# Loads of the stacked rows in DMAs of whole rows and in another order; mask copies per head

## The chip, the cores and the metric

The kernel runs as one program on 8 cores of one Trainium2 chip. A core has TensorE (PE, with its weight loads as PEld), VectorE (DVE), ScalarE (ACT), GpSimd (POOL) and the queues that issue DMAs: here SP's and ScalarE's. The metric is device time in microseconds of the slowest core. Times in traces count from the start of the span.

## The reference, cut to what matters

The input x has 4 sequences of 1024 tokens with 128 channels. The reference adds two layers to it, each on a layernorm of its input and with a layernorm of its output:

```python
x = x + _layernorm(_L0_attn_ref(_layernorm(x), w_attn, b_attn, w_proj, b_proj, w_assign))
x = x + _layernorm(_L0_ffn_ref(_layernorm(x), ...))
```

The first layer is an attention with 16 heads of 8 channels. The tokens are cut into 64 clusters of 16 tokens. A cluster's key and value are means of its tokens' keys and values, weighted by a softmax over `einsum(x_r, w_assign)`, the logits. Each group of 32 tokens attends to itself (causally) and to the clusters of earlier groups, in one softmax. Queries and keys go through a rotary table. The second layer is a full attention with 16 heads, followed by a layer of 8 experts of which each token uses the best two.

## The kernel before, in words

Each core computes 512 tokens. It holds all 1024 tokens of its sequence for keys and values in the first stages. The stages run one after the other in one program: `prepare1`, `attend1`, `prepare2`, `attend2`, `route`, `experts`. Each stage has a function for each engine, and the engines run their own lists of instructions in order, held together by semaphores. Nothing is reordered by a compiler: what stands ahead in an engine's list is issued first.

`prepare1` normalizes x, transposes it (L443), projects it to q and k in two halves of 512 tokens (L447, L448), and computes the logits. One small transpose (L450) turns the logits for the softmax; it stands behind the projections of both halves, and VectorE waits for it at L395 before it goes on. The matmuls that give scores run in bf16 and need about fp32 accuracy, so q and k are split into PARTS = 3 bf16 parts (`Qp`, `Kp`), on ScalarE and VectorE in turn. The parts are stored to scratch tensors in HBM: those of half 0 by SP (`store(sp, 0)`, L264 and L266), those of the cluster keys by ScalarE (L309), and those of half 1 by ScalarE (`store(act, 1)`), which then makes its copies of masks.

`attend1` needs, for each head, a stack of rows on the partitions: 64 rows of a mask product, then six products of parts (`PAIRS`) with 8 rows each, in all 48 rows (partitions 64 to 111), then 3 rows for the maxima. `Qst` holds the queries' side and `Kst` the keys' side, with the 64 cluster keys behind the 1024 keys of a head. The stacks are filled by DMAs from the scratch tensors. `STACK` names them as (first product, products): 3, 2 and 1 products. The queries' source of a DMA is one part, repeated in an outermost dimension of step 0 and count 3, 2 or 1; the keys' source is the first 3, 2 or 1 parts, which lie behind each other. The 16 heads are 4 groups (HG) of 4 heads (J).

SP's list in `attend1` is: Q of group 0, K of group 0, the wait for the stored cluster parts, the clusters' rows of all groups, Q of groups 1 to 3, K of groups 1 to 3. Then for each unit it waits for the transposed maxima (`mt`) and writes them as rows (L612). Behind the first of these it waits for ScalarE's stores and loads Q of half 1, behind the second K of half 1. A unit is one group for one half: units 0 to 3 are the groups with half 0, units 4 to 7 with half 1.

TensorE's list is written out ahead by `order()`: the score pieces of units 0 and 1 (four of a unit, L655 and L657, whose maxima VectorE takes at L724), with the transpose of unit 0's maxima ("turn", L665) behind its fourth piece, then chunks (L678, L683), whose exponentials ScalarE takes (L763), products with the values (L695, L700), and further pieces between them. A unit's first piece waits for its Q and K rows, for the clusters, the maxima rows' first content and the masks. Behind a unit's last piece VectorE splits the maxima into three parts (L733 to L736), and the turn of that unit waits for this split.

The 64 mask rows come once from HBM, for one head, and are copied to the others: by ScalarE for group 0 and the keys and queries of group 1 (L270, L274), by GpSimd for groups 2 and 3 (L326, L327) and for the queries of half 1 (L330), four heads in one instruction. Behind its copies GpSimd clears `Q2` for the second attention (L333).

Of the kernel before, what the change touches and what calls it, by code (L numbers as in the profile page):

```python
# [14 lines left out]
P = 128  # L15
B, T, C = 4, 1024, 128
CORES = 8
OWN = B * T // CORES
H, D = 16, 8
HG, J = 4, 4  # L20
# [7 lines left out]
TK = T + NCL  # L28
# [203 lines left out]
def prepare1(A, v):  # L232
# [44 lines left out]
    def scalar(act):  # L277
# [32 lines left out]
        store(act, 1)  # L310
        copy_query_masks(act, 1)
        copy_key_masks(act, 1)

    def gpsimd(pool):

        chain = Chain(pool, S["const"])
        chain(pool.memset(v.Vst[:, :, :, D:HW], 0.0))
        chain(pool.memset(v.Vcl[:, :, :], 0.0))
        chain(pool.memset(v.Vst[:, :, :, D:D + 1], 1.0))
        chain(pool.memset(v.Vcl[0:64, :, D:D + 1], 1.0))  # L320
        chain(pool.memset(v.Vcl[64:P, :, HW + D:HW + D + 1], 1.0))

        pool.wait_ge(S["values"], 1)
        pool.wait_ge(v.mask_loaded, 48)
        for g in (2, 3):
            pool.tensor_copy(v.Qst[0:MASKS, 0, g], over(v.Qst[0:MASKS, 0, 0, 0, :], J))  # L326
            pool.tensor_copy(v.Kst[0:MASKS, g].bitcast(fp32), over(v.Kst[0:MASKS, 0, 0, :].bitcast(fp32), J))                .then_inc(v.masked, 1)  # L327
        for g in range(HG):
            first = 0 if g else 1
            pool.tensor_copy(v.Qst[0:MASKS, 1, g, first:J], over(v.Qst[0:MASKS, 1, 0, 0, :], J - first)).then_inc(v.masked, 1)  # L330
        pool.wait_ge(v.masked, 2 + HG)
        for rows in (slice(HW, 2 * HW), slice(3 * HW, P)):
            chain(pool.memset(v.Q2[rows].bitcast(fp32), 0.0))  # L333
# [104 lines left out]
    def tensor(pe):  # L438
        pe.wait_ge(S["ident"], 16)
        for n in range(2):  # L440
# [3 lines left out]
            last.then_inc(S["turned"], 1)  # L444
            pe.wait_ge(S["w1"], 16)
# [3 lines left out]
        pe.wait_ge(S["lg"], 1)  # L449
        pe.transpose(v.ps[0:NT, 0, 0:P], v.lg[:, :], v.ident[:, :]).then_inc(S["lgT"], 1)  # L450
# [20 lines left out]
STACK = ((0, 3), (3, 2), (5, 1))  # L471


def load_queries(eng, v, h, gs, sem):

    for a, (row, n) in enumerate(STACK):
        src = v.q1_dram[h, a, :, gs.start * J:gs.stop * J, :].rearrange("d j n -> d (j n)")
        eng.dma_start(v.Qst[MASKS + row * D:MASKS + (row + n) * D, h, gs].rearrange("p g j n -> p (g j n)"), over(src, n, 0)).then_inc(sem, 16)


def load_keys(eng, v, h, gs, sem):

    for row, n in STACK:
        src = v.k1_dram[h, 0:n, :, gs.start * J:gs.stop * J, :].rearrange("a d j n -> (a d) j n")
        eng.dma_start(v.Kst[MASKS + row * D:MASKS + (row + n) * D, gs, :, h * 512:h * 512 + 512].rearrange("p g j n -> p (g j) n"),
                      src).then_inc(sem, 16)


def load_clusters(eng, v):

    for row, n in STACK:
        eng.dma_start(v.Kst[MASKS + row * D:MASKS + (row + n) * D, :, :, T:TK].rearrange("p g j n -> p (g j) n"),
                      v.c1_dram[0:n].rearrange("a d h n -> (a d) h n")).then_inc(v.c_loaded, 16)
# [39 lines left out]
def attend1(A, v):  # L533
# [65 lines left out]
    def sync(sp):  # L599
# [33 lines left out]
    def tensor(pe):  # L633
        n1 = n2 = turned = overs = 0
        for kind, u, k in STEPS:
            g, h = place(u)
            Q, K = v.Qst[0:MAX1, h, g], v.Kst[0:MAX1, g]
            if kind == "piece":
                if k == 0:
                    pe.wait_ge(v.q_loaded[2 if h else min(g, 1)], 16 * PARTS)  # L640
                    pe.wait_ge(v.k_loaded[2 if h else min(g, 1)], 16 * PARTS)
                    pe.wait_ge(v.c_loaded, 16 * PARTS)
# [813 lines left out]
```

## Time and profile before

| | before |
|---|---|
| median of 3 runs | 349.88 us (346.52 to 353.55) |
| the profiled execution | 346.57 us |
| its span, slowest core (core 3) | 344.8 us |
| spans of the 8 cores | 339.6 to 344.8 us |
| TensorE, matmul | 238.2 us busy (69%) |
| VectorE | 196.8 us busy (57%) |
| ScalarE | 158.6 us busy (46%) |
| GpSimd | 40.4 us busy (12%) |
| share of the chain that ended last | PE 56%, DVE 21%, DMA 9%, ACT 7% |

The profile is of one execution. Busy shares are averages over stages that have different limits, so the chain of waits, which goes back from the last instruction to what released it, is the part to read first. The granted clock is TensorE's, as a share of 2.4 GHz: 1.00 is that level and 0.50 is 1.2 GHz. `SPq` and `ACTq` are the issues of DMAs; in the chain a row with `DMA` is the time from an issue to the release of the one who waited. A row `issue` is time for which the profile shows no releaser.

### The profile page before, as it was taken

The page shows a single profiled execution, that of the slowest core. Times are in us where ns is not written, and L with a number is a line of the kernel's source. Part 1 is how long each engine was busy: PE and PEld are TensorE (multiplying, and loading weights), DVE is VectorE, ACT ScalarE, POOL GpSimd, SP SyncE. Part 2 cuts the span into 40 slices and gives each one's busy share as a digit, 9 for nine tenths or more (in the row PEclk, how much of TensorE's full clock was granted, in tenths as well). Part 3 has the DMA queues.
Part 4 walks back from the last instruction along what each step waited for, and adds up shares of the span by engine and source line. Part 5 has one row for each costly group of instructions (what it writes and reads, how often), then busy time and mean ns, then how long its engine had stood idle before and what let it go on. Part 6 is the DMA issues. An engine that isn't in the chain of part 4 may idle for free.

```text
span 344.8 us, 6084 instructions; the slowest of 8 cores (339.6 to 344.8 us)
## 1 busy us (share of the span) xinstructions
PE 238.2 (69%) x2407; PEld 140.3 (41%) x2407; DVE 196.8 (57%) x444; ACT 158.6 (46%) x274; POOL 40.4 (12%) x67
## 2 busy tenths in 40 slices
PE   1860306959998726305688767778878589999992
PEld 0350204635654413201345443233324337667772
DVE  4574445845781196608967698888580316432237
ACT  2562200614666513400434657778879435443341
POOL 4004960000000160300110000000010000000000
PEclk9995555876999985855555899999999969999998
DMA  6335531522200000649087000000000000000001
GB/s 169 61 90 143 83 78 61 89 27 67 66 4 3 0 1 2 238 117 189 5 244 247 4 0 5 2 0 3 3 3 2 0 2 0 1 2 0 2 0 30
DMA packets 17641, 17.63 MB, mean 51 GB/s; under 512 B 4919, under 2 KB 13687, under 8 KB 17511
## 3 DMA queue, kind: packets, MB, share of 16 engines
q1 hardware_dynamic: 16317, 16.41, 19.1%
q10 hardware_dynamic: 1296, 0.84, 0.9%
q8 instruction: 19, 0.31, 0.4%
q14 instruction: 9, 0.07, 0.1%
HBM read 12.85 MB, written 4.24 MB: 50 GB/s over the span
## 4 chain that ended last, share of the span: by engine, by line
PE 56%; DVE 21%; DMA 9%; ACT 7%; issue 4%; SPq 3%; ACTq 0%; DVEq 0%
DVE Mhalf L971 10%; PE ps L942 10%; PE ps L1263 9%; PE ps L1287 7%; DMA Kst<-k_parts 5%; PE ps L927 4%; PE ps L905 4%; PE ps L700 3%; ACT work L1028 3%; PE ps L683 2%; PE ps L655 2%; PE ps L695 2%; PE ps L678 2%; DMA ident<-in_c_ident 1%; DVE Mneg L724 1%
## 5 line engine op out<-in xcount | busy, mean ns | idle before, releaser
L1028 ACT ACTIVATE work<-ps 128x512 f32<-128x512 f32 x128 | 69.5, 594 | 50.3 <-PE ps L927 49.6
L971 DVE TENSOR_REDUCE Mhalf<-ps 128x2 f32<-128x1024 f32 x64 | 75.9, 1221 | 28.5 <-PE ps L905 28.2
L763 ACT ACTIVATE work<-ps 128x512 f32<-128x512 f32 x48 | 28.0, 598 | 47.3 <-PE ps L678 28.0
L724 DVE TENSOR_REDUCE Mneg<-ps 128x4 f32<-128x768 f32 x32 | 30.2, 957 | 28.6 <-PE ps L657 28.0
L905 PE MATMUL ps<-Qst,Q 51*128 51x512 bf16 x128 | 28.5, 468 | 25.8 <-DMA Qst<-k_parts 14.6
L942 PE MATMUL ps<-work,Vst 128*32 128x128 f32 (+1 forms) x704 | 37.8, 352 | 0.2 <-ACT work L1028 0.2
L655 PE MATMUL ps<-Kst,Qst 115*128 115x128 bf16 x128 | 19.5, 257 | 23.5 <-issue 15.7
L1303 ACT ACTIVATE work<-ps,b1T 128x512 f32<-128x512 f32 x32 | 21.6, 687 | 30.0 <-PE ps L1263 29.3
L1263 PE MATMUL ps<-hT,W 128*128 128x512 f32 x64 | 31.8, 644 | 1.0 <-ACT hT L1218 1.0
L927 PE MATMUL ps<-Q,Qst 51*128 51x128 bf16 (+1 forms) x352 | 27.5, 265 | 7.1 <-ACT work L1028 6.8
L1287 PEld LDWEIGHTS ps<-W,work 128*128 128x128 f32 x256 | 29.7, 192 | 3.3 <-issue 3.1
L1287 PE MATMUL ps<-W,work 128*128 128x128 f32 x256 | 29.7, 275 | 0.0
L1362 DVE SCALAR_TENSOR_TENSOR Z<-ps,EW,Z 128x128 f32<-128x128 f32 x32 | 9.2, 344 | 29.3 <-PE ps L1287 29.2
L655 PEld LDWEIGHTS ps<-Kst,Qst 115*128 115x128 bf16 x128 | 14.7, 120 | 27.3 <-issue 24.8
L942 PEld LDWEIGHTS ps<-work,Vst 128*32 128x32 f32 x704 | 20.4, 120 | 10.0 <-issue 4.8
L927 PEld LDWEIGHTS ps<-Q,Qst 51*128 51x128 bf16 x352 | 14.4, 104 | 21.1 <-ACT work L1028 13.5
L905 PEld LDWEIGHTS ps<-Qst,Q 51*128 51x128 bf16 x128 | 6.1, 97 | 40.9 <-DMA Qst<-k_parts 14.8
L657 PE MATMUL ps<-Kst,Qst 115*128 115x64 bf16 x128 | 18.7, 226 | 0.0
L1263 PEld LDWEIGHTS ps<-hT,W 128*128 128x128 f32 x64 | 12.6, 208 | 14.3 <-issue 14.3
L1118 POOL MEMSET Qst<- 32x4096 f32 x2 | 7.0, 3504 | 70.5 <-DVE XN L751 70.4
L700 PE MATMUL ps<-work,Vst 128*32 128x128 f32 x256 | 14.3, 302 | 0.1
L1014 POOL CAST Mpart<-Mneg 128x4 bf16<-128x4 f32 (+1 forms) x11 | 2.1, 188 | 103.7 <-DVE Mneg L978 103.7
(200 smaller groups left out, 295.9 us busy)
## 6 DMA issues: line engine op xcount, KB each, us to landing
W<-in_W SPq DMA_DIRECT2D x1, 2048.0 KB, 11.9
Qst<-k_parts SPq DMA_DIRECT2D x8, 192.0 KB, 3.5
k_parts<-work SPq DMA_DIRECT2D x1, 768.0 KB, 3.7
X<-in_x SPq DMA_DIRECT2D x2, 256.0 KB, 4.4
was<-in_w_assign SPq DMA_DIRECT2D x1, 512.0 KB, 7.4
q_parts<-work SPq DMA_DIRECT2D x4, 128.0 KB, 2.4
b2b<-in_b SPq DMA_DIRECT2D x1, 512.0 KB, 4.8
k_parts<-work SPq DMA_DIRECT2D x1, 512.0 KB, 3.2
```

What stands on the lines that cost most here:

```text
L655: pe.matmul(banks[:, j // 2, at:at + P], Q[:, j, q0:q0 + P], K[:, j, k0:k0 + P], start=True, stop=True)
L700: last = pe.matmul(v.ps[HW * j:HW * j + HW, 6, t * P:t * P + P], v.Vst[:, h * 4 + t, g * J + j, :], p[:, j * P:j * P + P], start=False, st ...
L724: dve.tensor_reduce(v.Mneg[s][:, :].rearrange("p (j t) -> p j t", j=J)[:, :, k], banks[:, :, 0:2 * (P + NCL)].rearrange("p a (j n) -> p a ...
L763: act.activation(v.ring[n % RING][:, :], v.ps[:, 4 + n % 2, :], ACT.Exp, scale=SCALE)\
L905: last = pe.matmul(banks[:, i, :], Q[rows, jp, t * P:t * P + P], K[rows, jp, half * 512:half * 512 + 512], start=True, stop=True)
L927: last = pe.matmul(v.ps[:, 4 + (n2 + i) % BANKS, a * nq:a * nq + nq], K[rows, jp, (kt + a) * P:(kt + a) * P + P], Q[rows, jp, :], start=Tr ...
L942: last = pe.matmul(v.ps[HW * j:HW * j + HW, 7, 0:nq], v.Vst[:, kt, g * J + j, :], p[:, a * nq:a * nq + nq], start=kt == 0, stop=kt == NT - 1)
L971: dve.tensor_reduce(highest, banks, AX.X, ALU.max, negate=True).then_inc(S["slot_free"], 1)
L1028: act.activation(v.ring[n % RING][:, :], v.ps[:, 4 + n % BANKS, :], ACT.Exp, scale=SCALE)\
L1263: pe.matmul(v.ps[:, f, :], v.W1[:, e, f * P:f * P + P], v.hT[:, 0:OWN], start=True, stop=True)\
L1287: last = pe.matmul(v.ps[:, out_bank(e, t), t * C:t * C + C], v.hid[e % 2 * FC + f][:, t * P:t * P + P], v.W2[:, e, f, :], start=f == 0, st ...
L1303: act.activation(v.hid[e % 2 * FC + f][:, :], v.ps[:, f, :], ACT.Relu, bias=v.b1T[:, e, f:f + 1])\
```

## The change

Five edits. The order of some lists changes, the number and form of the loads of `Qst`, and the form of GpSimd's copies.

```diff
 # ScalarE, prepare1
-        store(act, 1)
         copy_query_masks(act, 1)
         copy_key_masks(act, 1)
+        store(act, 1)
 # GpSimd, prepare1
         for g in (2, 3):
-            pool.tensor_copy(v.Qst[0:MASKS, 0, g], over(v.Qst[0:MASKS, 0, 0, 0, :], J))
-            pool.tensor_copy(v.Kst[0:MASKS, g].bitcast(fp32), over(v.Kst[0:MASKS, 0, 0, :].bitcast(fp32), J)).then_inc(v.masked, 1)
+            for j in range(J):
+                pool.tensor_copy(v.Qst[0:MASKS, 0, g, j], v.Qst[0:MASKS, 0, 0, 0, :])
+                last = pool.tensor_copy(v.Kst[0:MASKS, g, j].bitcast(fp32), v.Kst[0:MASKS, 0, 0, :].bitcast(fp32))
+            last.then_inc(v.masked, 1)
         for g in range(HG):
-            first = 0 if g else 1
-            pool.tensor_copy(v.Qst[0:MASKS, 1, g, first:J], over(v.Qst[0:MASKS, 1, 0, 0, :], J - first)).then_inc(v.masked, 1)
+            for j in range(0 if g else 1, J):
+                last = pool.tensor_copy(v.Qst[0:MASKS, 1, g, j], v.Qst[0:MASKS, 1, 0, 0, :])
+            last.then_inc(v.masked, 1)
 # TensorE, prepare1, in the loop over the halves n
             last.then_inc(S["turned"], 1)
+            if n:
+                pe.wait_ge(S["lg"], 1)
+                pe.transpose(v.ps[0:NT, 0, 0:P], v.lg[:, :], v.ident[:, :]).then_inc(S["lgT"], 1)
             pe.wait_ge(S["w1"], 16)
             ...
-        pe.wait_ge(S["lg"], 1)
-        pe.transpose(v.ps[0:NT, 0, 0:P], v.lg[:, :], v.ident[:, :]).then_inc(S["lgT"], 1)
 # loads of the stacks
-STACK = ((0, 3), (3, 2), (5, 1))
+Q_STACK = ((0, 0, 1), (1, 0, 1), (2, 0, 2), (4, 1, 2))
+K_STACK = ((0, 0, 3), (3, 0, 2), (5, 0, 1))
 def load_queries(eng, v, h, gs, sem):
-    for a, (row, n) in enumerate(STACK):
-        src = v.q1_dram[h, a, :, gs.start * J:gs.stop * J, :].rearrange("d j n -> d (j n)")
-        eng.dma_start(v.Qst[MASKS + row * D:MASKS + (row + n) * D, h, gs].rearrange("p g j n -> p (g j n)"), over(src, n, 0)).then_inc(sem, 16)
+    for row, a, n in Q_STACK:
+        src = v.q1_dram[h, a:a + n, :, gs.start * J:gs.stop * J, :].rearrange("a d j n -> (a d) (j n)")
+        eng.dma_start(v.Qst[stacked_rows(row, n), h, gs].rearrange("p g j n -> p (g j n)"), src).then_inc(sem, 16)
 # SP, attend1
         load_keys(sp, v, 0, slice(0, 1), v.k_loaded[0])
+        load_queries(sp, v, 0, slice(1, HG), v.q_loaded[1])
         sp.wait_ge(v.c_stored, 16 * PARTS)
         load_clusters(sp, v)
-        load_queries(sp, v, 0, slice(1, HG), v.q_loaded[1])
         load_keys(sp, v, 0, slice(1, HG), v.k_loaded[1])
```

`stacked_rows(row, n)` is the slice of partitions `MASKS + row * D` to `MASKS + (row + n) * D`. The entries of the new tables are (first product, first part, products). The DMAs of K and of the clusters keep their form (24, 16 and 8 rows). Those of Q become four, of 8, 8, 16 and 16 rows, with a source that names each row once. TensorE's waits for loads count four DMAs for Q.

## Rows read from the trace of the kernel before

**Rows 1.** Chain of waits of core 3, 25 to 75 us: start us, us, what.

```profile
28.03 4.70 DMA c_parts<-work
...
38.03 16.10 DMA Kst<-k_parts
54.22 0.27 PE ps L655
...
70.53 3.60 issue
```

**Rows 2.** Timeline of core 3, SP's queue and the first score matmul.

```profile
24.56 2.08 SPq L478 DMA_DIRECT2D Qst<-q_parts  x3
...
32.75 2.21 SPq L492 DMA_DIRECT2D Kst<-c_parts  x3
...
35.01 1.95 SPq L478 DMA_DIRECT2D Qst<-q_parts  x3
...
37.01 1.47 SPq L485 DMA_DIRECT2D Kst<-k_parts  x3
...
38.28 0.26 PE L655 MATMUL ps<-Kst,Qst 115*128 115x128 bf16 x1 [12.09 <-issue]
...
48.55 1.90 SPq L478 DMA_DIRECT2D Qst<-q_parts  x3
61.48 0.74 SPq L612 DMA_DIRECT2D Qst<-MT  x1
62.26 2.17 SPq L485 DMA_DIRECT2D Kst<-k_parts  x3
```

**Rows 3.** Chain of waits of core 3, the same matmul group in three units.

```profile
68.71 1.01 PE ps L695 x4
...
82.19 1.36 PE ps L695 x4
...
88.97 1.01 PE ps L695 x4
```

**Rows 4.** Windows: us, PE PEld DVE ACT POOL busy, clock, DMA share, GB/s.

```profile
30.00:33.50 3.50, 0.00 (x0) 0.00 (x0) 0.31 (x2) 1.02 (x1) 3.04 (x2) 0.50 0.78 228
34.50:38.00 3.50, 0.00 (x0) 0.00 (x0) 0.00 (x0) 1.80 (x1) 3.50 (x2) 0.50 0.21 37
...
56.00:62.00 6.00, 5.74 (x55) 4.26 (x56) 5.81 (x12) 1.39 (x3) 0.00 (x0) 0.50 0.13 57
64.00:73.00 9.00, 6.52 (x94) 3.80 (x91) 5.41 (x13) 4.56 (x8) 0.00 (x0) 0.98 0.75 89
70.00:72.50 2.50, 0.53 (x7) 0.34 (x5) 0.84 (x4) 0.60 (x1) 0.00 (x0) 1.00 0.56 65
...
72.50:82.50 10.00, 8.37 (x83) 5.15 (x85) 3.70 (x5) 3.18 (x6) 0.00 (x0) 0.51 0.15 42
```

**Rows 5.** Timeline of core 3, the logits' transpose and who waits for it.

```profile
17.67 0.42 PE L450 MATMUL ps<-ident,lg 128*8 128x128 f32 x1
...
18.13 0.28 DVE L395 TENSOR_REDUCE sm<-ps 8x8 f32<-8x128 f32 x1 [4.08 <-PE ps L450]
```

**Rows 6.** Timeline of core 3, ScalarE: its last store and second mask copy.

```profile
31.84 0.59 ACTq L266 DMA_DIRECT2D k_parts<-work  x1
...
34.30 2.00 ACT L274 ACTIVATE Kst<-Kst 64x2176 f32<-64x2176 f32 x1
```

**Rows 7.** Timeline of core 3, the split of unit 0 beside GpSimd.

```profile
43.21 1.80 DVE L734 TENSOR_TENSOR Mres<-Mneg,Mpart 128x16 f32<-128x16 f32 x1
45.04 1.83 DVE L735 CAST Mpart<-Mres 128x16 bf16<-128x16 f32 x1
...
45.04 3.65 POOL L333 MEMSET Q<- 32x2048 f32 x2
```

**Rows 8.** View of tile Qst: ns least/median/most, first and last start.

```profile
L330 POOL COPY Qst<-Qst x4: 1461/1887/1887, 38.0 to 43.1; 64x2048 bf16<-64x2048 bf16 x3, 64x1536 bf16<-64x1536 bf16 x1
```

**Rows 9.** Chain of waits of core 0, 57 to 65 us.

```profile
58.58 5.98 DMA Qst<-MT
```

More of the change, by code:

```diff
@@ L468, in prepare1, with stacked_rows @@
     return Stage(sync, scalar, gpsimd, vector, tensor)
-STACK = ((0, 3), (3, 2), (5, 1))
+Q_STACK = ((0, 0, 1), (1, 0, 1), (2, 0, 2), (4, 1, 2))
+K_STACK = ((0, 0, 3), (3, 0, 2), (5, 0, 1))
+def stacked_rows(row, n):
+    return slice(MASKS + row * D, MASKS + (row + n) * D)
 def load_queries(eng, v, h, gs, sem):
-    for a, (row, n) in enumerate(STACK):
-        src = v.q1_dram[h, a, :, gs.start * J:gs.stop * J, :].rearrange("d j n -> d (j n)")
-        eng.dma_start(v.Qst[MASKS + row * D:MASKS + (row + n) * D, h, gs].rearrange("p g j n -> p (g j n)"), over(src, n, 0)).then_inc(sem, 16)
+    for row, a, n in Q_STACK:
+        src = v.q1_dram[h, a:a + n, :, gs.start * J:gs.stop * J, :].rearrange("a d j n -> (a d) (j n)")
+        eng.dma_start(v.Qst[stacked_rows(row, n), h, gs].rearrange("p g j n -> p (g j n)"), src).then_inc(sem, 16)
 def load_keys(eng, v, h, gs, sem):
-    for row, n in STACK:
-        src = v.k1_dram[h, 0:n, :, gs.start * J:gs.stop * J, :].rearrange("a d j n -> (a d) j n")
-        eng.dma_start(v.Kst[MASKS + row * D:MASKS + (row + n) * D, gs, :, h * 512:h * 512 + 512].rearrange("p g j n -> p (g j) n"),
+    for row, a, n in K_STACK:
+        src = v.k1_dram[h, a:a + n, :, gs.start * J:gs.stop * J, :].rearrange("a d j n -> (a d) j n")
+        eng.dma_start(v.Kst[stacked_rows(row, n), gs, :, h * 512:h * 512 + 512].rearrange("p g j n -> p (g j) n"),
                       src).then_inc(sem, 16)
 def load_clusters(eng, v):
-    for row, n in STACK:
-        eng.dma_start(v.Kst[MASKS + row * D:MASKS + (row + n) * D, :, :, T:TK].rearrange("p g j n -> p (g j) n"),
-                      v.c1_dram[0:n].rearrange("a d h n -> (a d) h n")).then_inc(v.c_loaded, 16)
+    for row, a, n in K_STACK:
+        eng.dma_start(v.Kst[stacked_rows(row, n), :, :, T:TK].rearrange("p g j n -> p (g j) n"),
+                      v.c1_dram[a:a + n].rearrange("a d h n -> (a d) h n")).then_inc(v.c_loaded, 16)
 def store_part(eng, dram, side, a, src):
@@ L639, in tensor @@
                 if k == 0:
-                    pe.wait_ge(v.q_loaded[2 if h else min(g, 1)], 16 * PARTS)
-                    pe.wait_ge(v.k_loaded[2 if h else min(g, 1)], 16 * PARTS)
-                    pe.wait_ge(v.c_loaded, 16 * PARTS)
+                    pe.wait_ge(v.q_loaded[2 if h else min(g, 1)], 16 * len(Q_STACK))
+                    pe.wait_ge(v.k_loaded[2 if h else min(g, 1)], 16 * len(K_STACK))
+                    pe.wait_ge(v.c_loaded, 16 * len(K_STACK))
                     pe.wait_ge(v.maxima_set, 32)
```

1 line of the change is left out of this document (removed).

## The prediction

> **What bounds the kernel now.** I read the chain of waits of the slowest core first, from 25 to 120 us, since the change touches only the first third. Two waits on transfers stand in it. The stacked keys of groups 1 to 3 are the last thing that the second unit (u1) waits for: their last issue is at 38.03 and the first matmul of u1 follows at 54.22 [rows 1]. Later TensorE stands for 3.60 us from 70.53, called "issue", and what it waits for is the stacked keys of the second half, issued from 62.26 on [rows 1, 2]. The distance between the same matmul group of two units is 13.5 us across this stop (68.71 to 82.19) and 6.8 us in the next unit (82.19 to 88.97) [rows 3]. So the stop costs about 3.6 us of standing and 3 us of a clock that was at 0.51 (its level of 1.2 GHz) from 72.5 to 82.5, after 1.00 before it [rows 4].
>
> SP's timeline shows the order: Q of group 0, clusters from 32.75, then Q and K of groups 1 to 3 from 35.01 and 37.01, and the second half's Q at 48.55 [rows 2]. The windows show how fast such loads run. From 56 to 62 the second half's Q (768 KB) is the only traffic: 57 GB/s at a DMA share of 0.13, about 2 of 16 engines [rows 4]. Its first DMA has a repeated outermost dimension of 3, its second of 2. The second half's K, the same 768 KB in DMAs of 24, 16 and 8 rows, runs alone from 64 to 73: 89 GB/s at a share of 0.75, and in its tail (70 to 72.5) 65 GB/s at 0.56, about 9 engines [rows 4]. So many engines don't mean much rate for few rows.
>
> **The change part by part.**
> The transpose of the logits ahead. VectorE stood 4.08 us until TensorE's L450 at 17.67, which sits behind the projections of half 1 [rows 5]. Moved ahead, it can run at about 13.4, behind the four transposes of half 1 (an estimate: 4.3 us, the time of the projections and of the wait for them, before 17.67); it adds 0.42 us on TensorE where that waits for ScalarE anyway. What follows is held next by ScalarE's conversions, so I don't get 4 us: walking the order through with the measured durations, the last q and k parts of half 0 come 1.5 us and the clusters' parts 1.65 us earlier. SP's waits that ended at 24.56 and 32.75 [rows 2] then end at about 23.1 and 31.1. Bounds: 0 (another operand is late) and 2.2.
>
> Six loads instead of three, another order. Q of a group set is 4 DMAs instead of 3, at 0.69 us each (2.08 over 3 [rows 2]): +0.7 us of SP issue for each of three sets. SP's order becomes Q0 23.1 to 25.8, K0 (1.4) to 27.2, Q of groups 1 to 3 to 29.9 with no wait, the wait for clusters until 31.1, clusters (2.2) to 33.3, K1 (1.5) to 34.8. Before, Q1 and K1 were issued from 35.01 to 38.5 and ended at 54.1. Priced by [rows 4], Q1 (576 KB at 57 GB/s) took 10 us of that on its few engines, and K1 (576 KB at the K rate, 9 us for 768 KB) took 7. The two add up because they use the same rings in order; together 17, as seen.
>
> How fast is the new Q? No row shows it. The fast bound is 8 to 16 engines, each at the rate one has alone: 57 GB/s over 2.1 engines is 27 GB/s, so 576 KB on 8 engines take 2.7 us. The slow bound is the K rate, 7 us, since the new DMAs have 8 or 16 rows as K's tail has. I take 7, the nearest row by shape: the tail of 8-row DMAs ran at 65 GB/s with 9 engines, 7 GB/s each [rows 4]. By the Trainium skill, page "SBUF — State Buffer", section "Door 1: The DMA port swizzle", bandwidth follows the number of SBUF ports that the rows reach, at 27.2 GB/s for each four rows here; that speaks against this part of the change, as 8 rows would get about 54 GB/s on any number of engines, and the tail row agrees roughly. By the same skill's page "DMA: Bandwidth & Descriptors", section "Why a DMA increments its semaphore by 16 and not by 1", the outermost dimension sets the number of engines, so 3 would become 8; read alone it gives the fast bound and a gain of some 3 us more.
>
> The rings, then: Q0 24.6 to 26.9, K0 to 29.2, Q1 to 36.2, clusters (data in the 3.5 us from 34.5 at a share of 0.21 [rows 4]; I take 2) to 38.2, K1 7.0 more to 45.2. The point of the reorder is that Q1 now runs while SP waits for the clusters, where it cost nothing.
>
> Masks ahead of the stores on ScalarE. The two copies end at 36.3 [rows 6], 3.9 us in all. Put ahead, they run from 27.0 to 30.9 and push the end of the six stores' issue from 32.4 [rows 6] to 34.7. No one waits for them soon: SP asks for them after the first row transfer, 48.55 before and about 46.5 after. But their 768 KB, which moved at 228 GB/s with a share of 0.78 in 30 to 33.5 [rows 4] (3.4 us), now meet Q1, clusters and K1, which they did not meet before. Bounds 0 and 3.4 us on K1. I take 1, since half of them falls on engines 8 to 15 that have slack. K1 lands at 46.2.
>
> Is u1 then held by something else? The first unit starts when clusters land: 39.2 instead of 38.28 [rows 2]. Its pieces and the split's first operation took until 43.2, 4.9 us. Then L734 and L735, on 16 elements each, took 1.80 and 1.83 us, the first until GpSimd's last copy ended at 45.0, the second until its first memset did [rows 7]. With copies per head each such wait is at most 0.6, 1.4 for the rest of the split. So 39.2 + 4.9 + 1.4 + 0.3 for the transpose = 45.8, just before 46.2. u1 starts at 46.2: 8.0 us earlier.
>
> GpSimd's copies. L330 took 1461 ns for 1536 elements and 1887 ns for 2048 [rows 8]: 0.83 ns an element and 183 ns fixed. 23 copies of 512 at 0.61 and 8 of 544 at 0.64 are 19.1 us, against 14.9 for the eight copies of before (5 of 2048, 2 of 2176 and 1 of 1536). Those ended at 45.0, so they began near 30.4; the new ones start 1.65 earlier, at 28.8, and end at 47.9; the two memsets of 1.83 [rows 7] end at 51.6. All masks are there before use (unit 4 at 63). But u1's split, which was free before, now comes at 46.2 + 4.6 = 50.8, in the second memset: 0 to 3.6 us, 0.8 by this schedule. I take −0.5.
>
> The second half's loads. Q issues at 46.8 to 49.5 and its 768 KB take 9 instead of 13: until 58. The row transfer of u1 goes into the same rings behind them, as on core 0, where it took 5.98 us [rows 9]; it is issued at 54 (7.3 us after u1's start, as 61.48 is after 54.22) and lands at 58, while the first unit's chunks still run. K is issued at 54.8 to 57 (8.0 us after u1's start as before) and runs 58 to 67. It is needed 16.3 us after u1's start (70.53 less 54.22 [rows 1]), 62.5 to 63. So the second stop stays at about 4 us: −0.5. The clock of this stretch depends on how long TensorE stands; −2 to +2, I take 0.
>
> **Sum**: 8.0 − 0.5 − 0.5 = 7.0 us off, and what follows attention 1 shifts as a block. Against the profiled execution's own 346.57 us (span 344.8) that is 339.6. It lies at the low end of the runs shown (346.52 to 353.55, median 349.88), so I put the median 0.9 higher: 340.5.
>
> **The rivals.**
> A, fast rings (0.25): Q at 27 GB/s an engine. Clusters land at 36.6, K1 at 42.5; u1 starts at 43.0 by way of the first unit. 11.2 less 1.5 for the split, which then stands in the memsets: 336.9, median 338. For it: the 56 to 62 window [rows 4], each engine alone. Against it: the K loads.
> B, given back in the rings (0.20): stores cost their full 3.4 us, clusters 3.5. First unit at 42.5, K1 at 50; u1 starts near 50, and the second half's loads are crowded by another 1. 3 us gained: 343.5, median 344.5. For it: the reordered Q1 stands ahead of the clusters.
> C, nothing new in the rings (0.05): K1's 16.1 us are its own and Q1 has no part. Then only the earlier issue counts, 3.2 us: 343.4. Against it: K of the second half took 9 us for more bytes [rows 4].
> D, slower (0.05): clusters behind Q1. Q1 still at 57 GB/s takes 10, stores 3.4, clusters 3.5: from 29.2 that gives 46.1 for the clusters; the first unit ends at 52.5 and K1, at 9, at 55.1. The second half's loads follow 1 to 3 later. 348 to 350, median up to 351. It decides from the point at which Q1, stores and clusters take over 16 us together.
>
> **How the numbers follow.** Forecast 0.45, with its own range 337 to 343; the three costs inside it are the stores (0 to 3.4), the memsets (0 to 3.6) and the clock. The range 334 to 346.5 takes in A, B and C and leaves D and the far side of A out. A measurement of this kernel tells 2% (7 us) from no change. The forecast itself lies on that edge: 7.0 of 346.6 by its sum, 2.7% by the medians. So I count 0.7 of it as faster, and A whole: 0.57 faster. The rest of the forecast, B, C and most of D are within: 0.40. 0.03 is left for slower.
>
> **What would show it.** L450 before 14 and clusters' store some 1.6 earlier; the four Q DMAs ahead of the clusters and a DMA share over 0.5 while they run; first matmul at 37 to 40; u1's first matmul at 43 to 49 instead of 54.22; L734 of the first unit under 0.7 us and GpSimd's copies near 0.6; L733 or L735 of u1 stretched by a memset; a second stop of 3 to 5 us with the clock down behind it. It is wrong if K1 still lands 16 us behind its issue, if the first matmul comes after 42, or if the second stop goes or doubles.

## The result, and the profile after

The kernel before has a median of 346.69 us in 7 runs (346.46 to 353.55), the changed one 344.46 us in 7 (342.74 to 352.66). The ratio is 0.991 (0.989 to 0.994): about 3 us faster, inside the 2% that were called no change. The forecast was 340.5 us, a gain of 7.0 us against the profiled execution. The profiled execution after took 344.11 us against 346.57.

A single core is a poor guide here: the spans of the eight cores go from 335.4 to 342.3 us after, and from 339.6 to 344.8 before. So the table has means over the eight cores of each profiled execution, in us from the start of the span, read from the timelines. "Unit 0" and "unit 1" are their first score matmuls. "Rows u0" is the issue of unit 0's maxima rows, right behind which SP issues Q of the second half. "Chunk u1" is the first of unit 1's chunk matmuls (L688 after, L678 before), which needs its maxima rows. "Unit 4" is the first score matmul of the second half. The ratios in this text and the last column, the mean span over all executions with their number in brackets, go by the chip's faster state alone, since in the slower one the cores of a die are granted a lower clock and take some per cent longer. Executions of one kernel differ in their mean span by up to 3.7 us (f1: 335.2 to 338.9), so a small difference between two rows of single executions tells nothing, and where "span" and the last column differ, the last column is the better number.

```
kernel                        unit 0  rows u0  unit 1  chunk u1  unit 4  end of att. 1  span   all
before                         34.9    44.9     52.1     64.1     72.0      116.1      341.5  341.6 (64)
after                          37.6    47.7     47.4     62.5     71.0      113.0      338.2  338.5 (4)
e4 after, repeated Q           43.5    50.7     50.4     72.1     78.8      120.5      345.8  345.6 (2)
h1 before, only the new Q      33.5    43.5     47.0     59.1     66.5      110.2      335.4  335.9 (2)
e3 clusters first              34.4    48.1     47.9     62.8     71.1      113.2      338.2  339.1 (7)
e1 whole copies                38.8    46.4     46.2     61.0     69.6      112.1      336.8  337.8 (2)
h4 clusters first and whole    33.2    43.4     46.3     57.6     66.0      109.6      335.4  335.2 (5)
e9 logits late                 40.6    50.2     49.9     65.4     73.9      116.0      341.2  340.6 (5)
e10 stores first               38.9    48.2     47.9     63.6     72.2      114.3      338.9  339.1 (8)
e2 masks on ScalarE            38.8    44.8     45.2     59.3     67.6      111.1      336.5  335.9 (4)
f1 e2 and clusters first       33.7    41.8     47.9     59.5     67.3      110.9      336.7  336.8 (9)
f2 f1, K later                 33.7    41.6     48.5     59.9     72.7      116.5      340.5  340.5 (1)
f3 f1, K earlier               34.3    41.9     49.0     66.2     72.5      113.9      339.6  339.4 (9)
f4 f1, rows by GpSimd          34.5    42.9     49.6     65.0     71.8      114.9      340.4  341.1 (6)
g1 f1, one load of 48 rows     34.1    42.0     42.1     54.0     58.7      101.1      326.2  324.8 (3)
g2 g1, Q first                 38.8    44.8     44.6     56.1     60.9      102.8      327.5  327.7 (4)
h2 g1, K in three DMAs         32.1    40.1     42.0     54.2     61.6      105.1      329.7  330.1 (2)
h3 g1, copies per head         32.7    48.2     47.9     59.6     64.3      105.6      331.9  332.0 (2)
```

From the end of the first attention to the end of the span it is 225.4 us before and 225.2 after (means of 224.1 to 226.3 in all kernels). So what follows does shift as a block, and every gain or loss is made in the first third. Unit 1 gained 4.7 us, its chunks only 1.6, unit 4 only 1.0, the end of the first attention 3.1. Unit 0 and its rows came 2.7 to 2.8 us later than before.

The page after (its lines on the span, the busy time and the chain; the core is core 2):

```profile
span 342.3 us, 6110 instructions; the slowest of 8 cores (335.4 to 342.3 us)
...
PE 238.4 (70%) x2407; PEld 141.6 (41%) x2407; DVE 198.4 (58%) x444; ACT 158.6 (46%) x274; POOL 43.5 (13%) x90
...
PE 55%; DVE 24%; ACT 8%; issue 6%; DMA 5%; SPq 1%; ACTq 1%; DVEq 0%
```

The busy time of the engines hardly changed; DMA's share of the chain fell from 9% to 5%, and VectorE's rose from 21% to 24%. The chain of waits after, core 2, start and us:

```profile
40.49 3.69 DVE Mpart L743
...
44.41 1.63 DVE Mpart L745
...
46.60 0.27 PE ps L665
...
53.86 7.12 DMA Qst<-MT
...
61.02 0.41 PE ps L688 x2
...
67.18 2.58 issue
69.76 0.27 PE ps L665
```

The transfer of the keys, 16.10 us of the chain before [rows 1], has left it. In its place stands VectorE's split of the maxima (L743, L745). Further on two waits follow each other: unit 1's maxima rows took 7.12 us from issue to landing (7.12 to 9.04 on all eight cores; 5.98 on core 0 before [rows 9]), and then the stop before the second half, 2.58 us here and 1.44 to 3.07 on all cores, 3.60 before [rows 1]. SP's queue and the windows of core 2 (us, busy PE, PEld, DVE, ACT, POOL, clock, DMA share, GB/s):

```profile
23.80 1.79 SPq L488 DMA_DIRECT2D Qst<-q_parts  x4
...
31.22 2.31 SPq L502 DMA_DIRECT2D Kst<-c_parts  x3
...
33.57 1.29 SPq L495 DMA_DIRECT2D Kst<-k_parts  x3
47.71 1.60 SPq L488 DMA_DIRECT2D Qst<-q_parts  x4
53.86 0.77 SPq L622 DMA_DIRECT2D Qst<-MT  x1
54.67 2.16 SPq L495 DMA_DIRECT2D Kst<-k_parts  x3
```

```profile
35.00:40.00 5.00, 3.08 (x32) 2.47 (x32) 3.19 (x4) 0.00 (x0) 5.00 (x10) 0.50 0.65 114
40.00:47.00 7.00, 0.70 (x7) 0.54 (x8) 6.31 (x6) 0.00 (x0) 6.88 (x10) 0.50 0.00 0
48.00:57.50 9.50, 8.90 (x87) 5.93 (x87) 8.44 (x18) 2.99 (x5) 0.00 (x0) 0.60 0.75 91
57.00:68.50 11.50, 7.85 (x89) 4.36 (x85) 5.20 (x11) 4.53 (x8) 0.00 (x0) 0.85 0.75 70
```

Between 40 and 47 nothing is transferred: the keys of groups 1 to 3 had landed by 40, and unit 1 began at 46.6 because of the split. It is so on all eight cores: the last bytes of these keys came at 40.0 to 43.8 us (mean 41.8), the split ended at 45.9 to 48.3 (mean 47.0), and unit 1 began 0.4 us behind it. The first cast of the split took 0.17 to 4.97 us (mean 2.7); on core 1, where it took 0.17, unit 0 itself had begun last, at 41.5. The queries of the second half ran from 48 to 57.5 at a share of 0.75, where the old form had 57 GB/s at 0.13 [rows 4]. The 91 GB/s of that window hold some other transfers too: 0.86 MB, of which the queries are 0.79.

### The profile page after: what moved, and what is told of

It is laid out like the page before. It is cut to its first block, busy times and chain, and to the rows that moved or that the text cites. A ratio compares the mean times of both kernels' runs of the same rounds, so it can differ in the third digit from the quotient of the medians.

```text
span 342.3 us, 6110 instructions; the slowest of 8 cores (335.4 to 342.3 us)
## 1 busy us (share of the span) xinstructions
PE 238.4 (70%) x2407; PEld 141.6 (41%) x2407; DVE 198.4 (58%) x444; ACT 158.6 (46%) x274; POOL 43.5 (13%) x90
## 4 chain that ended last, share of the span: by engine, by line
PE 55%; DVE 24%; ACT 8%; issue 6%; DMA 5%; SPq 1%; ACTq 1%; DVEq 0%
DVE Mhalf L981 10%; PE ps L952 10%; PE ps L1273 9%; PE ps L1297 7%; PE ps L937 4%; PE ps L915 4%; PE ps L710 3%; ACT work L1038 3%; DVE Mneg L734 2%; PE ps L665 2%; PE ps L693 2%; DMA Qst<-MT 2%; PE ps L705 2%; PE ps L688 2%; PE ps L720 1%
## 5 line engine op out<-in xcount | busy, mean ns | idle before, releaser
L1273 PE MATMUL ps<-hT,W 128*128 128x512 f32 x64 | 31.1, 631 | 1.0 <-ACT hT L1228 1.0
```

Source lines behind the costliest of these rows:

```text
L1273: pe.matmul(v.ps[:, f, :], v.W1[:, e, f * P:f * P + P], v.hT[:, 0:OWN], start=True, stop=True)\
```

## The experiments

**e1: GpSimd's copies whole again.** Edit of after, for both loops of GpSimd:

```diff
-            for j in range(0 if g else 1, J):
-                last = pool.tensor_copy(v.Qst[0:MASKS, 1, g, j], v.Qst[0:MASKS, 1, 0, 0, :])
+            pool.tensor_copy(v.Qst[0:MASKS, 1, g, first:J], over(v.Qst[0:MASKS, 1, 0, 0, :], J - first)).then_inc(v.masked, 1)
```

> The changed kernel with GpSimd's mask copies as before, four heads in one instruction. Theory A: the second unit starts at 46.6 us on core 2 because the first cast of the split (40.49, 3.68 us) got nowhere while GpSimd's short copies followed each other without a gap, until the last ended at 44.1. With long copies they end near 41.1 (26.6 + 14.5), so the first cast waits under 1 us, the second one memset at most (1.8), and the second unit starts at 43 to 44.5 on most cores, 2 to 3.5 earlier; the whole is 1 to 3 us faster than the changed kernel (about 340 to 342 against 343). Theory B: the second unit waits for the stacked keys' transfers, which land just before 46; then it starts at 46 to 47 again and the time is the same within 1 us.

Ratio to before 0.989 (0.987 to 0.992); unit 1 at 46.2 instead of 47.4, and a mean span of 336.8 instead of 338.2 in the profiled executions, 337.8 instead of 338.5 in all. Neither theory had this: the gain at unit 1 is 1.2 us, not 2 to 3.5, and at the end it is not told from nothing. Unit 0 came at 38.8 here, 1.2 us later than after, near the end of the copies. The timelines of VectorE and GpSimd, first after, core 2, then e1, core 2:

```profile
40.49 3.68 DVE L743 CAST Mpart<-Mneg 128x16 bf16<-128x16 f32 x1
44.20 0.17 DVE L744 TENSOR_TENSOR Mres<-Mneg,Mpart 128x16 f32<-128x16 f32 x1
44.41 1.61 DVE L745 CAST Mpart<-Mres 128x16 bf16<-128x16 f32 x1
...
35.73 8.40 POOL L332 COPY Qst<-Qst 64x512 bf16<-64x512 bf16 x15
44.20 3.65 POOL L336 MEMSET Q<- 32x2048 f32 x2
```

```profile
42.75 0.24 DVE L740 CAST Mpart<-Mneg 128x16 bf16<-128x16 f32 x1
...
35.98 6.97 POOL L330 COPY Qst<-Qst 64x1536 bf16<-64x1536 bf16 x4
43.01 3.66 POOL L333 MEMSET Q<- 32x2048 f32 x2
```

The cast of 16 elements stood until the fifteenth short copy was done at 44.13, though a copy ended every 0.56 us. It was not let in between them. A second thing counts beside this: all short copies together took 17.5 us of this core (26.62 to 44.13), the whole ones 14.5 (28.42 to 42.95).

**e2: the second half's masks by ScalarE.** GpSimd makes its copies for groups 2 and 3 and no others; ScalarE makes the rest behind its stores.

```diff
         store(act, 1)
+        act.wait_ge(v.masked, 2)
+        for g in range(HG):
+            first = 0 if g else 1
+            act.activation(v.Qst[0:MASKS, 1, g, first:J], over(v.Qst[0:MASKS, 1, 0, 0, :], J - first), ACT.Copy).then_inc(v.masked, 1)
```

> The changed kernel with the mask copies of half 1 taken from GpSimd and given to ScalarE, four heads in one instruction, behind its stores (ScalarE has nothing to do from 29 to 50 us). GpSimd's last copy then ends at 35.8 and its memsets at 39.5, before the first split at 40.5. Theory A (VectorE's split was held by GpSimd): the four operations take 0.8 us, the second unit starts at 41.5 to 43 (46.6 to 48.7 before), 4.5 to 5.5 earlier, and the whole is 3 to 5 us faster than the changed kernel, if the stacked keys of half 1 come as much earlier. Theory B (transfers hold the second unit): start at 45 to 47, less than 1 us faster.

0.987 (0.981 to 0.993). Unit 1 at 45.2, later than the 41.5 to 43 of theory A. The first cast took 0.17 us on all eight cores. With the split free, the first unit itself is the bound on three cores (unit 1 starts 0.3 to 0.4 us behind the split on cores 1, 4 and 5), and it waits for the clusters; on the others, core 2 among them, the keys come last. Chain of core 2, the store of the clusters' parts and the keys of groups 1 to 3:

```profile
27.78 8.41 DMA c_parts<-work
...
39.52 7.65 DMA Kst<-k_parts
```

The clusters' store took 8.41 us behind the queries' load (4.70 in [rows 1]), and the keys only 7.65 instead of 16.10: Q1 has indeed moved ahead of K1 in the rings, as the prediction had it, and the clusters paid.

**e3: clusters ahead of the first head groups' queries.**

```diff
-        load_queries(sp, v, 0, slice(1, HG), v.q_loaded[1])
         sp.wait_ge(v.c_stored, 16 * PARTS)
         load_clusters(sp, v)
+        load_queries(sp, v, 0, slice(1, HG), v.q_loaded[1])
```

> The changed kernel with SP's order as before: clusters ahead of Q of groups 1 to 3; all else as changed. Theory A: clusters land near 34.5, the first unit starts 1 to 4 us earlier than with the change (35.8 to 41.5 there), K of groups 1 to 3 lands near 42, but the split is still held until the last short copy ends at 44, so the second unit starts at 46 to 47.5 as with the change, and the time is the same within 1 us: the new order is worth nothing as long as GpSimd holds the split. Theory of the prediction: the order is what took Q off the path; without it the second unit starts 5 us or more later, at 51, and the time is 3 us or more longer.

0.995 (0.992 to 0.997). Unit 0 comes 3.2 us earlier (34.4), unit 1 at 47.9, the span stays at 338.2 (339.1 in all executions). The order does move the keys: their last bytes come at 45.7 us (mean of the cores) here and at 41.8 after. But the split ends at 47.4 here and at 47.0 after, and covers both; its first cast took 5.55 to 7.59 us here. Undone alone, the order that the prediction called the point of the reorder is worth 0.5 us at unit 1 and 0.6 at the end, neither told from nothing.

**e4: the repeated source of Q back, all else as after.**

```diff
-Q_STACK = ((0, 0, 1), (1, 0, 1), (2, 0, 2), (4, 1, 2))
+Q_STACK = ((0, 0, 3), (3, 1, 2), (5, 2, 1))
-    src = v.q1_dram[h, a:a + n, :, ...].rearrange("a d j n -> (a d) (j n)")
+    src = over(v.q1_dram[h, a, :, ...].rearrange("d j n -> d (j n)"), n, 0)
```

> The changed kernel with Q loaded in the three DMAs of before, whose source is one part repeated 3, 2 or 1 times in the outermost dimension; the order stays as changed. If few engines (about 2 of 16, 57 GB/s) are the price of that form, the 768 KB of half 1's Q take 13 to 14.5 us again instead of 4.5, the row transfer of the second unit lands behind them, at 62 to 64, and the third and later units start 1 to 3 us later; Q of groups 1 to 3 takes 9 us, from 25 to 34, and holds clusters and K behind it, so that the first unit starts at 38 to 42 and K lands at 44 to 47. Time 1 to 4 us longer than the changed kernel. If the form is worth nothing because the destination's few rows set the rate, all stays within 1 us.

1.012 (1.009 to 1.014): slower than before, and 7.1 us longer than after (345.6 against 338.5), where 1 to 4 were expected. The other four edits together cost some 4 us without this one (345.6 against 341.6). Chain of core 2, unit 1's maxima rows behind the second half's Q:

```profile
57.99 13.80 DMA Qst<-MT
```

**e9: the transpose of the logits back behind the projections. e10: ScalarE's stores ahead of its mask copies again.**

```diff
 # e9, TensorE
-            if n:
-                pe.wait_ge(S["lg"], 1)
-                pe.transpose(v.ps[0:NT, 0, 0:P], v.lg[:, :], v.ident[:, :]).then_inc(S["lgT"], 1)
 # e10, ScalarE
+        store(act, 1)
         copy_query_masks(act, 1)
         copy_key_masks(act, 1)
-        store(act, 1)
```

> The changed kernel with the logits' transpose back behind the projections of half 1. The prediction gave it 1.65 us on the clusters and GpSimd's start. Then everything before the second unit comes 1.5 to 2 us later here: GpSimd's copies end at 46 instead of 44.1, the second unit starts at 48.5 to 49.5 (47.4 mean), and the time is 1 to 2 us longer than the changed kernel. Rival: other waits cover it, and the time is the same within 0.5 us.

> The changed kernel with ScalarE's stores of half 1 ahead of its two mask copies, as before. The prediction had the order push the stores 2.3 us back. The trace of the change shows ScalarE's queue issuing stores while its copies run, so the order should be worth nothing: same within 0.5 us, second unit at 47 to 48. If the stores' bytes 1 to 2 us earlier matter for the clusters' loads, the first unit moves by 1 us, still hidden by the split.

e9: 0.996 (0.992 to 1.001), unit 1 2.5 us and the span 3.0 us later than after in the profiled executions, the span 2.1 us in all. e10: 0.992 (0.988 to 0.996), the same as after. Why the order on ScalarE costs nothing, its timeline after shows (core 2):

```profile
24.89 1.91 ACT L270 ACTIVATE Qst<-Qst 64x2048 bf16<-64x2048 bf16 x1 [2.46 <-issue]
...
24.94 0.55 ACTq L264 DMA_DIRECT2D q_parts<-work  x1
26.18 0.64 ACTq L264 DMA_DIRECT2D q_parts<-work  x1
...
26.70 2.00 ACT L274 ACTIVATE Kst<-Kst 64x2176 f32<-64x2176 f32 x1
```

The stores are issued while the copies ahead of them still run.

**f1 to f4: where the second half's time goes.** Base f1 is e2 with e3. f2 loads K of the second half one unit later, f3 right behind its Q, f4 lets GpSimd's queue issue the maxima rows.

```diff
 # f2
-            if u == 1:
+            if u == 2:
                 sp.wait_ge(v.k_stored[1], 16 * PARTS)
 # f3
-            if u == 1:
-                sp.wait_ge(v.k_stored[1], 16 * PARTS)
+                sp.wait_ge(v.k_stored[1], 16 * PARTS)   # behind load_queries(sp, v, 1, ...) of u == 0
 # f4: in a list of GpSimd, for each unit
+            pool.wait_ge(S["mt"], u + 1)
+            pool.dma_start(v.Qst[MAX0:MAX1, h, g].rearrange("p j (t q) -> p (j t) q", q=P), v.MT[u % SLOTS][0:PARTS * M, :])
```

> The changed kernel with half 1's mask copies on ScalarE and with SP's old order, clusters ahead of Q of groups 1 to 3. Theory A: with Q ahead, its bytes fill the rings in which the clusters' stores and loads also run, so the first unit starts 3 to 4 us late (36 to 42 against 33 to 35.5 with clusters first), and this was hidden only by the split. With the split free the second unit is held by K of groups 1 to 3: issued 3 us earlier here, it should start at 40 to 43 (45.2 mean with Q first), end attention 1 at 106 to 109 and take 337 to 339.5. Theory of the prediction: Q first takes Q off the path; then the second unit starts later here than with Q first, at 46 or more, and the time is not shorter.

> As f1_act_masks_clusters_first, with K of half 1 issued behind the rows of the third unit instead of the second's. It tells what holds the second unit's row transfer, 12 KB that took 6 to 8 us. If it is the 768 KB of K issued right behind it, the rows land 2 to 3 us after their issue here, and the third unit's are held instead; the stop before the fifth unit grows by 2 to 5 us. If it is something ahead of it in the queue, it takes 6 to 8 us again.

> As f1_act_masks_clusters_first, with K of half 1 issued right behind Q of half 1, ahead of the second unit's rows. Theory A (the second stop comes from K's late issue): K is issued 6 to 7 us earlier, the stop of 1 to 3 us before the fifth unit goes, and the clock stays up; the second unit's rows are issued while K runs and land at its end, 0 to 3 us later than in f1. Net 2 to 5 us faster than f1. Rival: the rows behind K cost as much as the stop did, and the time is the same within 1 us.

> As f1_act_masks_clusters_first, with all row transfers of attention 1 issued by GpSimd's queue instead of SP's; K of half 1 is issued by SP when the same maxima are ready. If the rows are held because they share SP's rings with the stack loads, the second unit's rows land 2 to 4 us after issue instead of 6 to 8, and the time falls by 1 to 3 us. If the engines or the destination are shared whatever the queue, they take 6 to 8 us again and the time is the same or 0.5 us longer, by the slower issue.

f1: 0.991 (0.986 to 0.995). Unit 1 came at 47.9 where theory A had 40 to 43. Against e2, with Q first and unit 1 at 45.2, this is the side of the prediction's theory: once the split is free, Q first is worth 2.7 us at unit 1. At the end it is 0.9 at most (335.9 against 336.8). f2, a single run: 345.55 us; chunk u1 comes no sooner (59.9 against 59.5), and the stop before unit 4 grows. f3: 0.995 (0.992 to 0.998); chunk u1 comes 6.7 us later. f4: 1.000 (0.995 to 1.004). f3 and f4 are slower than f1, which no theory had. In f4, SP issues Q of the second half at 41.32 (core 2), 0.7 us ahead of unit 0's rows, which in f1 lead it. The chains, f2 core 2, f3 core 1, f4 core 2:

```profile
64.83 8.00 issue
```

```profile
55.38 13.59 DMA Qst<-MT
```

```profile
42.06 17.53 DMA Qst<-MT
```

So the K load has no better place: later, unit 4 waits for it, and earlier, the 12 KB of unit 1's rows wait behind it for 13.59 us. A queue of another engine does not pass the loads either: on GpSimd's, behind this Q and the rest of K of groups 1 to 3, even unit 0's rows took 17.53 us. What has to go is the length of the loads.

**g1 and g2: one DMA of 48 rows.** The scratch tensors hold each product's part in the order of the stack (a part that stands in several products is stored as often), so that each load is one DMA of 48 rows. g1 stands on f1, g2 has Q of groups 1 to 3 ahead of the clusters as after.

```diff
-        v.q1_dram, v.k1_dram = (dram(f"{n}_parts1", [2, PARTS, D, H, 512]) for n in "qk")
+        v.q1_dram, v.k1_dram = (dram(f"{n}_parts1", [2, H * D, len(PAIRS), 512]) for n in "qk")
+STACK = slice(MASKS, MASKS + ROWS)
+def stack_rows(dram, gs):
+    return dram[gs.start * J * D:gs.stop * J * D].rearrange("(j d) i n -> (d i) j n", d=D)
 def load_queries(eng, v, h, gs, sem):
+    eng.dma_start(v.Qst[STACK, h, gs].rearrange("p g j n -> p (g j) n"), stack_rows(v.q1_dram[h], gs)).then_inc(sem, 16)
```

> As f1_act_masks_clusters_first, but the parts of q, k and clusters are stored in HBM six times over in the stack's order (a store names a part 1, 2 or 3 times), and each load is one DMA of 48 rows. Theory: the loads are slow because DMAs of 8, 16 and 24 rows put four rows on each of the first 8 engines and two or less on the rest, one after the other; 48 rows on 16 engines are 3 each. Then K of groups 1 to 3 lands 8 to 10 us after its issue (14 to 18 in f1), 768 KB of half 1 take 5 to 6 us each (9 to 11), the second unit starts at 40 to 43, the second stop goes, and the time is 333 to 337, 2 to 3% under the kernel before. The stores double to 1.5 MB a half, which costs 1 to 3 us at the first load. Rival: the rate is set by the few rows' side or by HBM and not by the spread; K takes 14 or more again and the doubled stores make it 2 to 4 us slower than f1.

> As g1_one_load_clusters_first, with Q of groups 1 to 3 ahead of the clusters, as in the change. If loads are short, the order matters less: within 1.5 us of g1. The clusters' store, which shares the rings with Q, should land 1 to 3 us later than in g1, and the first unit with it; K of groups 1 to 3 has less ahead of it and lands 1 to 3 us earlier.

g1: 0.949 (0.944 to 0.954), a median of 329.68 against 346.61 us and under the 333 to 337 expected. g2: 0.958 (0.955 to 0.961), 2.9 us longer than g1 (327.7 against 324.8). SP's queue and the windows of g1, core 4:

```profile
43.10 0.42 SPq L485 DMA_DIRECT2D Qst<-q_parts  x1
49.18 0.76 SPq L616 DMA_DIRECT2D Qst<-MT  x1
49.98 0.43 SPq L490 DMA_DIRECT2D Kst<-k_parts  x1
```

```profile
44.00:50.00 6.00, 5.82 (x58) 4.33 (x57) 5.81 (x11) 2.18 (x4) 0.00 (x0) 0.50 0.88 130
51.00:57.00 6.00, 6.00 (x86) 3.10 (x83) 3.68 (x9) 3.02 (x6) 0.00 (x0) 0.89 0.87 135
```

The same 768 KB take 6 us where the four DMAs of after took 9.5 and the three of K 11.5. Of this factor of 1.58, the share of engines at work is 1.17 (0.88 to 0.75), and the rest, about 1.35, the rate of a working one. The number of DMAs, their spread over the engines and the form of the source change together in g1, and which of them counts is not tested apart. The Trainium skill, page "SBUF — State Buffer", section "Door 1: The DMA port swizzle", has the bandwidth go by the ports that the rows of one transfer reach: two for 8 rows here, eight for these 48, and by its figures up to 218 GB/s. The trace agrees in the direction, 130 to 135 against 65 for a tail of 8 rows [rows 4], not in the size: by the same figures the tail would have 54.

**h1 to h4: the parts taken one at a time, from the other side.** h1 is the kernel before with the new form of Q alone. h2 is g1 with K in three DMAs of 24, 16 and 8 rows (its scores pair other products, so it stands for the time only). h3 is g1 with GpSimd's copies per head as in after. h4 is after with the clusters first and whole copies.

```diff
 # h1, on before
+Q_STACK = ((0, 0, 1), (1, 0, 1), (2, 0, 2), (4, 1, 2))
 # h2, on g1
+    for row, n in ((0, 3), (3, 2), (5, 1)):
+        src = v.k1_dram[h, 0:n, :, gs.start * J:gs.stop * J, :].rearrange("a d j n -> (a d) j n")
 # h3, on g1: copies of GpSimd as in after, none of them on ScalarE
 # h4, on after: the edits of e1 and e3
```

> The kernel before with nothing changed but the form of the Q loads: four DMAs of 8, 8, 16 and 16 rows in place of three with a repeated source. With Q first, this form was worth 7.5 us (e4_repeated_q). Here K of groups 1 to 3 is issued right behind Q, and both are short of the first 8 engines; f1 showed K landing 14 to 18 us after its issue with the new form, 16.1 before with the old one. Theory: alone it gives 0 to 2 us at the second unit (start at 50 to 52 against 52.1 mean) and 2 to 4 us at the fifth, because Q of half 1 leaves the rings 5 us earlier; time 1 to 3 us under the kernel before. Rival: the form is worth its 7 us in any order.

> As g1_one_load_clusters_first, with only Q and the clusters in one load of 48 rows, and K stored and loaded as in the change, in DMAs of 24, 16 and 8 rows. The rows of the stacks are then ordered differently on the two sides, so the scores pair other products: read for its time only. Theory: K is half of the bytes and has four rows on each of the first 8 engines, so the gain of g1 is about halved: K of groups 1 to 3 lands 9 to 12 us after issue, the second unit starts at 43 to 45 (42.1 in g1, 47.9 in f1), the fifth at 62 to 64, and the time lies 5 to 7 us above g1. Rival: Q's imbalance alone was the cause; then within 2 us of g1.

> As g1_one_load_clusters_first, with half 1's masks copied by GpSimd head by head, as in the change, instead of by ScalarE. If the split behind GpSimd's copies is what comes next once the transfers are short, the second unit starts when the last copy has ended, at 47 to 48 (42.1 in g1), and the time lies 4 to 6 us above g1, near 334. If it isn't, within 1 us of g1.

> The changed kernel with both the old order (clusters ahead of Q) and the old copies (four heads in one instruction); the logits' transpose, the Q form and ScalarE's order stay changed. h1 gave 335.4 (mean of the cores' spans) with the Q form alone, the change 338.2, with only the order undone 338.1, with only the copies undone 336.9. If order and copies hide each other, each worth nothing or little alone, then both undone give 333.5 to 336, at least 2 us under the change, and the split ends before K lands. If they add, 336.5 to 337.

h1: the times spread from 340.98 to 348.24 us (median 345.98 against 346.29) and give no ratio. The mean span is 335.9 in the two executions of the last column (335.4 and 336.3), 5.7 less than before, and unit 1 comes 5.1 us earlier. So the rival was nearer than the theory of 1 to 3 us: the form is worth most of its 7 us without the new order. h4: 0.983 (0.979 to 0.986), with a mean span of 335.2. h2: 0.970 (0.963 to 0.977), 5.3 us above g1 as expected. h3: 0.970 (0.963 to 0.977), 7.2 us above g1. VectorE and GpSimd of h3, core 0, then VectorE of h4, core 0, beside its whole copies:

```profile
38.61 8.57 DVE L737 CAST Mpart<-Mneg 128x16 bf16<-128x16 f32 x1
...
38.75 8.40 POOL L332 COPY Qst<-Qst 64x512 bf16<-64x512 bf16 x15
```

```profile
37.91 1.83 DVE L740 CAST Mpart<-Mneg 128x16 bf16<-128x16 f32 x1
39.77 1.80 DVE L741 TENSOR_TENSOR Mres<-Mneg,Mpart 128x16 f32<-128x16 f32 x1
41.60 1.81 DVE L742 CAST Mpart<-Mres 128x16 bf16<-128x16 f32 x1
...
36.41 6.98 POOL L330 COPY Qst<-Qst 64x1536 bf16<-64x1536 bf16 x4
```

Beside long copies each operation of the split waits for one copy and then gets in, three times 1.8 us. Beside short ones the first of them waits for the whole run: 8.57 us (6.14 to 9.33 over the cores), and unit 1 comes 5.8 us later than in g1. e3 and h4, which differ in the form of the copies alone and start within 0.2 us of each other, part the two costs: the split ends 4.6 us earlier in h4 (42.8 against 47.4), and 2.8 us of this is that the whole copies end earlier (42.6 against 45.3); the rest is that the split's operations got in before the end. The Trainium skill, page "SBUF — State Buffer", section "Who interferes with whom", has a cast of VectorE and a GpSimd instruction lock each other out for the length of one instruction; h4's rows agree: no operation waited longer than one copy. After's and h3's casts stood for up to 15 copies in a row. Why they were not let in between two of them no run shows; the whole copies follow each other as closely.

## Why the prediction was right and wrong

**Bounds of before.** Right that the keys of groups 1 to 3 held unit 1 and that a stop stood before the second half. Mis-sized: I took core 3's 54.22 for unit 1. The mean over the cores is 52.1, so 2.1 of the 8.0 us were that core's own and could not show in the other seven.

**Form of Q.** Right, and its price is where the gain is: 7.1 us of span between e4 and after, 5.7 between before and h1. The rate taken, that of K, fits: 9.5 us for 768 KB where 9 were forecast, with the share over 0.5. Rival A, engines at 27 GB/s each, is out by the same row.

**Order of the loads.** The mechanism was right (K landed 7.65 us after its issue in e2, and its last bytes came 3.9 us earlier after than in e3), and the wrong thing was its worth. It was costed as the point of the reorder; alone it gives 0.5 us at unit 1 and 0.6 at the end (e3) because what K gains in the rings unit 0 pays in the clusters' store, and the split then stands between. With short loads it costs 2.9 us (g2 against g1).

**Copies per head.** This step failed. "With copies per head each such wait is at most 0.6" stood against a measured 3.68 (up to 4.97 on the eight cores), and 8.57 in h3. I read the length of a wait off one copy, where the cast was held until the whole run had ended. Unit 1 was forecast at 46.2 by the landing of the keys and began at 47.4 (46.6 on core 2), by the split: the last bytes of the keys had come at 41.8 in the mean, and the number was near by luck. The same split holds unit 0's rows and, behind them, Q of the second half. Undone alone, the copies give 0.7 us (e1), not told from nothing; with the order undone too 3.9 (h4 against e3), and given to ScalarE once the loads are short 7.2 (g1 against h3).

**Edits that mask each other.** With clusters first and whole copies both (h4) the kernel is 3.3 us better than after, while each alone gives −0.6 (e3) and 0.7 (e1): whichever of the two waits is left covers the other. The gain of h4 does not come at unit 1, which starts as in e1 (46.3 and 46.2). It comes at the end of unit 0's split: in e1 that is late because unit 0 is, in e3 because of the short copies. Unit 0's rows go out at 43.4 in h4, 46.4 in e1, 48.1 in e3 and 47.7 after, the second half's Q right behind them, and chunk u1 comes at 57.6, 61.0, 62.8 and 62.5. The five edits together give 3.1, and the new form of Q alone (h1) 5.7.

**Logits' transpose.** Right in direction: 1.65 forecast at the clusters; in e9 unit 1 is 2.5 us later and the span 2.1 over all executions, which does not tell the size from the forecast. On top of clusters first with whole copies it gives nothing that the spans tell (335.9 in h1, 335.2 in h4). That it pays only where the clusters are late would fit this, and is not shown apart.

**ScalarE's order.** Wrong in its mechanism: the copies do not push the stores by 2.3 us, since the queue issues beside them. The 1 us on K1 was not there (e10).

**GpSimd's end.** The copies ran back to back at 0.56 us each and ended at 44.1 (44.7 in the mean), not 47.9: they started at 26.62, not 28.8, and took 17.5 us, not 19.1. So the split of unit 1 did not meet the memsets and the −0.5 fell away.

**The second half.** The forecast was −0.5; measured, 4.7 us at unit 1 shrank to 1.0 at unit 4 and 3.1 at the end of the first attention. The step that failed is "lands at 58, while the first unit's chunks still run": issued at 53.86, unit 1's rows came at 60.98, and chunk u1 followed 15.1 us after unit 1's first matmul instead of 12.0. An earlier unit 1 issues its rows earlier against a Q load that still takes 9.5 us, and that load itself went out later: it was forecast at 46.8, earlier than core 3's 48.55 [rows 2], but the mean over the cores was 45.8 before and 48.5 after, since unit 0 and its split came late. h4 and e1 part this: unit 1 starts at 46.3 and 46.2 and its rows go out at 53.6 and 53.4, but the load of Q went out at 44.3 and 47.2, and chunk u1 follows the issue of the rows by 4.1 us (at 57.6, near the forecast 58) and by 7.6. K of the second half was forecast from 58 to 67 and ran from 57 to 68.5. The stop itself was forecast at 4 and took 1.4 to 3.1. What became of TensorE's clock in between and what it gave back between unit 4 and the end I did not test apart.

**The sum.** By the profiled executions, of the 7.0 us forecast 2.1 are the reference core, 1.2 the later start of unit 1, by the split, 0.6 more than the 1.0 allowed was lost between unit 1 and the end of the first attention, and 0.2 came back after it: 3.3. Rival B had given nearly this time (343.5), but by a first unit at 42.5 and keys at 50; they came at 37.6 and 41.8. D did not happen: the clusters came in time. What the forecast missed is a bound by unit 0's split, at unit 1 and at the second half's Q, that none of the cases had as its own.

## What to carry to other kernels

When a short operation must get in beside a run of others on a shared port, don't cut the run into short instructions: here fewer long ones let it in at each end and were done 2.8 us sooner, and a run given to ScalarE was not met at all (0.17 us for the cast in e2). Yet h4, with whole copies on GpSimd, was no slower than f1 with them on ScalarE (335.2 against 336.8). Load stacked rows in one DMA that has all of them in its outermost dimension, and store what is repeated as often as the load wants it: this took 12.0 us off f1 (g1), and a small DMA behind such a load waits less (chunk u1 came 4.4 us behind the issue of unit 1's rows in h3, 7.7 in e3). And take a landing time from all cores before it enters a sum, name what holds the next unit when that transfer is gone, and follow what the same wait holds further on.

## What was not expected of the hardware

A cast of VectorE over 16 elements stood 3.68 and 8.57 us beside back-to-back GpSimd copies of 0.56 us each, but at most 1.83 us beside copies of 1.9 (h4). A DMA of 12 KB took 7.12 us behind a load of 768 KB in the same rings, 13.80 behind the same bytes with the repeated source, and 17.53 from GpSimd's queue beside two loads. ScalarE's queue issued a DMA 0.05 us after the start of a copy of 1.91 us that stood ahead of it in the list. Windows over the load of the same 768 KB show 57, 91 and 130 GB/s for three forms of it.
